# Four residual graph layers on 100,000 nodes: first-level messages in columns, third norm moved beside the second level, full-width products

## The diff under test

- Level A: the message of an isolated row was formed in row layout (subtract x and the bias from the result, multiply by the factor, turn to columns). Now the down product is multiplied in columns by the factor, which TensorE spreads over the columns (8 small products per block) and ScalarE copies to SBUF. The blocks' rows are taken in halves instead of pairs. The level's slots start one slot earlier and the level has one step less.
- The third norm of isolated rows (bias, square, sum, root, reciprocal, scaling, store to t4) leaves level A. During level B the rows are loaded again from t3, one block for every two chunks, and stored to t4.
- Products and transposes of the levels that used 64 rows or columns of the array use 128. The message buffers are zeroed once.
- 46 dense blocks instead of 44 come ahead of the isolated ones, none instead of 4 among them, and 54 instead of 52 after them. 8 instead of 14 blocks of the widened copy of x are made before the chain starts.

```diff
@@ -34,9 +34,9 @@
-EXT_EARLY = 14
-DENSE_FIRST = 44
-DENSE_MIXED = 4
+EXT_EARLY = 8
+DENSE_FIRST = 46
+DENSE_MIXED = 0
@@ -376,7 +378,7 @@
-        SECOND = list(itertools.accumulate(int(a.stage == 1) for a in REAL))
+        SECOND = list(itertools.accumulate(int(a.stage == 1 and not a.iso) for a in REAL))
@@ -614,13 +630,10 @@
-                        for to, frm in in_two(blocks(t2_d[E:2 * E, :])[a.b], n_view(h2_r[a.b % 2][:, :])):
+                        for to, frm in in_pairs(blocks(t2_d[E:2 * E, :])[a.b], h2_r[a.b % 2]):
...
-                        for to, frm in in_two(blocks(t3_d[E:2 * E, :])[a.b], n_view(x2_r[a.r3][:, :])):
-                            sp.dma_start(to, frm).then_inc(s1_sem[a.b % 2], 16)
-                        sp.wait_ge(Cn["rows2"], SECOND[a.n])
-                        for to, frm in in_two(blocks(t4_d[E:2 * E, :])[a.b], n_view(x3_r[a.r3][:, :])):
+                        for to, frm in in_pairs(blocks(t3_d[E:2 * E, :])[a.b], x2_r[a.r3]):
@@ -931,12 +974,21 @@
                                 for h in range(2):
-                                    mm = T.matmul(run.cols[h * D:h * D + D, k * R:(k + 1) * R], xs_rows[a.b % 4][:, 2 * k + h, 0:D],
+                                    mm = T.matmul(run.cols[h * D:h * D + D, k * R:(k + 1) * R], xs_rows[a.b % 4][:, k + 4 * h, 0:D],
                                                   ident[0:R, 0:R], start=True, stop=True)
...
                         mm.then_inc(Cn["rowsT"], 1)
+                        if a.iso and a.stage == 0:
+
+                            at_least(pe, LA["facT"], a.b)
+                            for k in range(4):
+                                for h in range(2):
+                                    mm = T.matmul(bank[0][h * D:h * D + D, k * R:(k + 1) * R],
+                                                  xs_rows[a.b % 4][:, k + 4 * h, D + 1:D + 2].to_broadcast([R, D]),
+                                                  ident[0:R, 0:R], start=True, stop=True)
+                            mm.then_inc(LA["fac"].sem, 1)
                     a = unit(run, n)
@@ -977,31 +1029,25 @@
-            def tiles_to_cols(dst, src, width=128):
+            def tiles_to_cols(dst, src):
                 for k in range(TC):
-                    mm = turn(dst[0:width, k * R:(k + 1) * R], src[:, k * 128:k * 128 + width], R, width)
+                    mm = turn(dst[:, k * R:(k + 1) * R], src[:, k * 128:(k + 1) * 128], R, 128)
                 return mm
...
                 for k in range(TC):
-                    mm = turn(dst[0:R, k * 128:k * 128 + D], src[0:D, k * R:(k + 1) * R], D, R)
+                    mm = turn(dst[0:R, k * 128:(k + 1) * 128], src[:, k * R:(k + 1) * R], 128, R)
                 return mm
-            def down_rows(dst, h, w, depth=128, width=D):
+            def down_rows(dst, h, w):
                 for k in range(TC):
-                    mm = T.matmul(dst[0:R, 128 * k:128 * k + width], h[0:depth, k * R:(k + 1) * R], w[0:depth, 0:width],
-                                  start=True, stop=True)
+                    mm = T.matmul(dst[0:R, 128 * k:128 * k + 128], h[:, k * R:(k + 1) * R], w[:, :], start=True, stop=True)
                 return mm
...
                 if c := behind(b, 1):
-                    k, p, q = c
-                    at_least(pe, LA["msg"], k + 1)
-                    at_least(pe, LA["agg"], 2 * k)
-                    tiles_to_cols(MT, m_r[p]).then_inc(LA["msgT"].sem, 1)
-                if c := behind(b, 2):
                     k, p, q = c
@@ -1046,7 +1092,7 @@
-                    T.matmul(HT[:, 0:CH], w_top[1][0:D, :], lxT[p][0:D, :], start=True, stop=True).then_inc(LB["up"].sem, 1)
+                    T.matmul(HT[:, 0:CH], w_top[1][:, :], lxT[p][:, :], start=True, stop=True).then_inc(LB["up"].sem, 1)
@@ -1094,7 +1140,7 @@
-                    down_rows(AT, agg[p], g_out, D + 1, D + 1).then_inc(LE["aggT"].sem, 1)
+                    down_rows(AT, agg[p], g_out).then_inc(LE["aggT"].sem, 1)
@@ -1125,9 +1171,9 @@
-                        to, tile = OT[0:R, 128 * i:128 * i + D], slice(i * R, (i + 1) * R)
-                        T.matmul(to, lhid2[p][:, tile], w_dn[2][:, 0:D], start=True, stop=False)
-                        mm = T.matmul(to, l_in[q][:, tile], x_dn[:, 0:D], start=False, stop=True)
+                        to, tile = OT[0:R, 128 * i:128 * i + 128], slice(i * R, (i + 1) * R)
+                        T.matmul(to, lhid2[p][:, tile], w_dn[2][:, :], start=True, stop=False)
+                        mm = T.matmul(to, l_in[q][:, tile], x_dn[:, :], start=False, stop=True)
@@ -1171,8 +1217,12 @@
                         A.activation(xT[a.b3][:, :], run.cols[:, 0:CH], ACT.Copy).then_inc(Cn["xT"], 1)
+                        if a.iso and a.stage == 0:
+                            at_least(act, LA["fac"], a.b + 1)
+                            at_least(act, LA["msg"], a.b - 1)
+                            A.activation(a_fac[a.b % 2][:, :], bank[0][:, 0:CH], ACT.Copy).then_inc(LA["facT"].sem, 1)
                     a = unit(run, n - 5)
-                    if a and a.stage == 1:
+                    if a and a.stage == 1 and not a.iso:
                         act.wait_ge(Cn["ssum2"], SECOND[a.n])
@@ -1498,17 +1562,11 @@
-                        at_least(dve, LA["msg"], a.b - 1)
-                        at_least(dve, iso_sem0[a.b % 2], 32 * (a.b // 2))
+                        at_least(dve, iso_sem0[a.b % 2], 64 * (a.b // 2))
...
-                        V.tensor_tensor(n_view(h0_r[a.b % 2][:, :]), n_view(run.rows[a.b2][0:R, :]), xs_rows[a.b % 4][:, :, 0:D],
-                                        ALU.subtract).then_inc(Cn["h0"], 1)
-                        dve.wait_ge(Cn["h0"], a.b + 1)
-                        V.tensor_tensor(n_view(h0_r[a.b % 2][:, :]), n_view(h0_r[a.b % 2][:, :]), row_bias(0, TB),
-                                        ALU.subtract).then_inc(Cn["h0b"], 1)
...
-                        at_least(dve, iso_sem1[a.b % 2], 96 * (a.b // 2))
+                        at_least(dve, iso_sem1[a.b % 2], 128 * (a.b // 2))
@@ -1576,6 +1632,10 @@
+                        if a.iso and a.stage == 0:
+                            at_least(dve, LA["facT"], a.b + 1)
+                            at_least(dve, LA["agg"], 2 * a.b - 2)
+                            V.tensor_tensor(a_msg[a.b % 2][:, :], product, a_fac[a.b % 2][:, :], ALU.mult).then_inc(LA["msg"].sem, 1)
@@ -1631,47 +1691,42 @@
...
-                if c := behind(b, 0):
-                    k, p, q = c
-                    dve.wait_ge(Cn["h0b"], k + 1)
-                    dve.wait_ge(Cn["info"], k + 1)
-                    at_least(dve, LA["msgT"], k - 1)
-                    V.tensor_tensor(by_tile(m_r[p][:, :]), by_half(h0_r[p][:, :]),
-                                    block_scalar(info_r[:, k * TB:(k + 1) * TB, 1]), ALU.mult).then_inc(LA["msg"].sem, 1)
-                if c := behind(b, 4):
+                if c := behind(b, 3):
...
-                if c := behind(b, 1):
+                if c := behind(b, 0):
...
-                    at_least(dve, LA["msgT"], k + 1)
+                    at_least(dve, LA["msg"], k + 1)
...
-                    V.tensor_tensor_scan(agg[p][0:D, :], l_k[q][0:D, :], MT[0:D, 0:CH], init, ALU.mult, ALU.add)\
+                    V.tensor_tensor_scan(agg[p][0:D, :], l_k[q][0:D, :], a_msg[p][0:D, :], init, ALU.mult, ALU.add)\
...
-                    V.tensor_tensor_scan(agg[p][D:128, :], l_k[q][D:128, :], MT[D:128, 0:CH], agg[p][0:D, CH - 1:CH],
+                    V.tensor_tensor_scan(agg[p][D:128, :], l_k[q][D:128, :], a_msg[p][D:128, :], agg[p][0:D, CH - 1:CH],
@@ -1733,8 +1786,28 @@
+            def third(k):
+                for step, b in third_steps(k):
+                    if step == "y":
+                        dve.wait_ge([F["ld0"], F["ld1"]][b % 2], 32 * (b // 2) + 32)
+                        at_least(dve, F["rows"], b)
+                        V.tensor_tensor(n_view(y_r[:, :]), n_view(x2_r[b % 2]), row_bias(2, TB), ALU.add).then_inc(F["y"], 1)
+                    if step == "ssum":
+                        dve.wait_ge(F["sq"], b + 1)
+                        at_least(dve, F["std"], b)
+                        V.tensor_reduce(ss_b[:, :], n_view(sq_b[:, :]), AX_X, ALU.add).then_inc(F["ssum"], 1)
+                    if step == "rows":
+                        dve.wait_ge(F["std"], b + 1)
+                        V.reciprocal(rs_b[:, :], sd_b[:, :]).then_inc(F["rstd"], 1)
+                        dve.wait_ge(F["rstd"], b + 1)
+                        at_least(dve, [F["st0"], F["st1"]][b % 2], 32 * (b // 2))
+                        V.tensor_tensor(n_view(x3_r[b % 2]), n_view(y_r[:, :]), spread(rs_b[:, :], TB), ALU.mult)\
+                         .then_inc(F["rows"], 1)
+
...
-            lagged_slots(slot_b, 5)
+            lagged_slots(slot_b, 5, third)
+            for r in range(2):
+                dve.wait_ge([F["st0"], F["st1"]][r], 32 * len(range(r, NI, 2)))
```

(59 more changed lines are left out.)

65 lines of the change are left out of this document (35 added, 30 removed).

## What the kernel has to compute

```python
h = relu(x @ W1 + b1) @ W2                       # level 0 (GCN), level 1 is alike with edge weights
norm = dinv[src] * dinv[dst]
out  = segment_sum(norm[:, None] * h[src], dst) + dinv**2 * h + b2   # the self loop is the second term
x1 = layernorm(x  + level0(x))                   # x: 100000 x 64; 25000 edges, sorted by dst
x2 = layernorm(x1 + level1(x1))                  # hidden 128; convolution, relu, convolution
x3 = layernorm(x2 + gat(x2))                     # softmax over a node's incoming edges, plus bias
x4 = layernorm(x3 + mlp([x3, segment_sum(mlp([x3[src], x3[dst], edge_attr]), dst)]))
```

## The kernel as it stood

| | |
|---|---|
| median of 3 runs | 3154.1 us (3152.27 to 3154.79) |
| the profiled execution: own time, span | 3156.02 us, 3154.2 us |
| busy, share of the span: PE, DVE, ACT, POOL | 75%, 64%, 44%, 68% |
| mean granted TensorE clock, of full speed | 0.801 |
| DMA | 325.17 MB, mean 103 GB/s |
| chain that ended last | POOL 44%, issue 20%, DVE 15%, PE 9%, DMA 7% |

### Profiler output for the unedited kernel

How to read it: one execution, slowest core, us unless ns; L and a number is a source line. 1 busy time by engine, 2 the same in 40 slices (tenths; PEclk the granted TensorE clock), 3 DMA queues, 4 the chain that set the end, 5 groups by cost and what they waited for, 6 DMA issues and landing times.

```text
span 3154.2 us, 38824 instructions
## 1 busy us (share of the span) xinstructions
PE 2371.4 (75%) x10432; PEld 1265.5 (40%) x10432; DVE 2022.3 (64%) x4003; ACT 1380.8 (44%) x2530; POOL 2153.0 (68%) x1658
## 2 busy tenths in 40 slices
PE   0789999918777748999788886999477476666665
PEld 0334444404444425666444443444244333333332
DVE  4356788808999975555499995787699643333332
ACT  2566677705444431222255555777333132323232
POOL 5677877778666208888588746888232378888887
PEclk9889999958888865555689988999776587777777
DMA  7896422223656453444344443444356522222221
GB/s 221 263 293 180 96 58 55 46 39 68 142 123 143 112 113 77 98 98 99 66 101 114 104 103 76 107 102 100 78 140 152 136 65 54 54 54 59 54 54 25
DMA packets 591991, 325.17 MB, mean 103 GB/s; under 512 B 507881, under 2 KB 553061, under 8 KB 591778
## 3 DMA queue, kind: packets, MB, share of 16 engines
q1 hardware_dynamic: 518177, 276.01, 34.1%
q0 software_dynamic: 73600, 46.68, 8.6%
HBM read 190.77 MB, written 130.70 MB: 102 GB/s over the span
## 4 chain that ended last, share of the span: by engine, by line
POOL 44%; issue 20%; DVE 15%; PE 9%; DMA 7%; SPq 4%; ACT 1%; DVEq 0%; ACTq 0%; POOLq 0%
POOL g_row L782 28%; POOL x_with_info L789 8%; POOL out_rows L789 7%; DMA x_with_info<-wide 3%; DVE rT L1579 2%; PE bank L969 2%; DVE ss L1498 2%; PE pair L949 2%; DMA l_b<-t_x 1%; DVE x_r L1560 1%; SPq L685 1%; PE bank L887 1%; PE pair L887 1%; DMA g_row<-t_x,gidx 1%; SPq L547 1%
## 5 line engine op out<-in xcount | busy, mean ns | idle before, releaser
L782 POOL DMA_INDIRECT g_row<-t_x,gidx x600 | 800.5, 1334 | 350.6 <-issue 180.9
L1188 ACT ACTIVATE hid<-pair,b_up 128x1000 f32<-128x1000 f32 x375 | 406.2, 1083 | 68.1 <-PE pair L950 67.2
L969 PE MATMUL bank<-hid,w_dn 128*64 128x500 f32 x750 | 421.3, 645 | 0.0
L970 PE MATMUL bank<-hid,w_dn 128*64 128x500 f32 x750 | 421.3, 645 | 0.0
L782 POOL DMA_INDIRECT g_row<-x_with_info,src_i x200 | 266.5, 1332 | 116.8 <-DVE h_r L1504 59.0
L949 PE MATMUL pair<-xT,w_top 64*128 64x500 f32 x550 | 335.6, 693 | 13.1 <-ACT hid L1188 10.7
L782 POOL DMA_INDIRECT g_row<-in_x,dst_i x200 | 262.1, 1310 | 112.7 <-issue 65.7
L950 PE MATMUL pair<-xT,w_bot 64*128 64x500 f32 x550 | 335.9, 693 | 0.0
L782 POOL DMA_INDIRECT g_row<-t_h,gidx x200 | 260.3, 1302 | 94.8 <-issue 85.1
L789 POOL DMA_INDIRECT out_rows<-n_r,fidx x200 | 251.9, 1260 | 63.2 <-issue 60.7
L789 POOL DMA_INDIRECT x_with_info<-info_r,sidx x200 | 240.9, 1204 | 60.9 <-issue 60.9
(11 more groups left out here) (251 smaller groups left out, 5348.5 us busy)
## 6 DMA issues: line engine op xcount, KB each, us to landing
x_in<-in_x_cols SPq DMA_DIRECT2D x100, 250.0 KB
x_with_info<-wide SPq DMA_DIRECT2D x50, 476.0 KB
wide<-in_x SPq DMA_DIRECT2D x50, 448.0 KB
out_rows<-x_r SPq DMA_DIRECT2D x100, 224.0 KB
l_k<-keep_row SPq DMA_DIRECT2D x150, 125.0 KB
t_x<-x_r SPq DMA_DIRECT2D x75, 224.0 KB
l_a<-t_x SPq DMA_DIRECT2D x150, 112.0 KB
l_k<-on_row SPq DMA_DIRECT2D x50, 250.0 KB
```

Of the source, the lines that this page charges most:

```text
L782: return g.indirect_dma_start(out=to, out_offset=None, in_=table, in_offset=bass.IndirectOffsetOnAxis(ap=index[:, tile:tile + 1], axis=0), ...
L969: T.matmul(run.down[0:D, 0:CH], w_dn[a.stage][:, 0:D], hid[a.b2][:, 0, :], start=True, stop=True)
L970: T.matmul(run.down[D:128, 0:CH], w_dn[a.stage][:, 0:D], hid[a.b2][:, 1, :], start=True, stop=True)\
L1188: A.activation(hid[a.b2][:, :, :], run.up[a.b2][:, :, 0:CH], ACT.Relu, bias=b_up[:, a.stage:a.stage + 1]).then_inc(Cn["hid"], 1)
```

## On the chip

Run time went down by 1.6%.

The changed kernel takes 3106.6 us (median, 3103.36 to 3109.43) against 3154.4 us: ratio 0.9843, 95% interval 0.9823 to 0.9864. That is 48 us faster; 94 us were forecast, and 3106.6 us lies inside the range.

A forecast was written before the change was run, and what follows sets the result against it. VectorE was taken to pace level A, then VectorE and GpSimd's gathers about equally. Sum: 3154 - 95 (level A) - 8 (earlier gathers) - 10 (level B) + 19 (level C) = about 3060 us, range 3020 to 3115.

The forecast's parts named there:

- Level A would run at VectorE's remaining work or the gathers' pace, 13.5 us a block: Level A: after the change VectorE and GpSimd's gathers limit it about equally at 13.5 us a block, 95 us saved.
- its chain of waits between engines: Level A, slower side: waits between engines limit it, so that it brings only 60 us instead of 95.
- Level A had 17 to 18 us a block to come down from: Level A before the change: 19 blocks in 350 us, some 17 to 18 us each, with VectorE setting the pace.
- Each VectorE pass taken off a block would count in full: Level A: seven VectorE passes fewer and one more at 683 ns, 4.1 us a block, plus about 1.3 us for mixed dense blocks.
- Full width would lift TensorE's clock: Level B: full-width products lift TensorE's clock from 0.50, as the dense chain using both array halves has 1.00.
- The way to the slower side: Level B's clock stays at 0.50, 50 chunks get 100 us longer; with level A bringing only 60 us, about 3195 us.
- Level B would gain 10 us and absorb the third norm: Level B: runs at the gathers' pace, 1.6 us each, 10 us saved; VectorE, busy 55%, has room for the third norm.
- Two dense blocks fit in the idle time before level A, two cost 19 us in level C: Two blocks are free in the dense chain's idle 640 to 660 us; two cost busy VectorE 19 us in level C.
- An earlier start, 8 us: Start of level A: the earlier start may bring the gathers forward by 8 us.
- Nothing from level D on: From level D to the end: a forecast difference of 0 us.

## Looking back

### Why the prediction was right in its direction and twice too large

The kernel got 48 us faster (3154.4 to 3106.6 us), where 94 us were forecast. The main cause of the shortfall is level A, the stage that pushes gathered source rows through the dense chain beside the first level's aggregation. It was to give 95 us and gave 24, because a wait of TensorE and VectorE for each other held it at 15.4 us a block of 1000 rows; with that wait taken out, it gave 68.

- **Level A would run at VectorE's remaining work or the gathers' pace, 13.5 us a block: wrong, and the step that failed.** VectorE did set the pace before (busy 236 of 250 us), and its work did fall (to 187 of 250). The next limit was neither of the two that were priced but a round trip between TensorE and VectorE, about 15.4 us a block. TensorE waited 4.0 us in each block, ahead of four products, until VectorE had emptied the bank that they write; VectorE reached that step only behind the down product of the slot before, and waited for TensorE in turn. Putting those four products behind the chain's in TensorE's order, with no work changed, made level A 44 us shorter and the kernel 3066.6 us. The same move in the kernel before brought nothing (3156.0 us, ratio 1.0016), so the round trip was no limit there. The forecast had named "its chain of waits between engines" only as a way to the slower side.
- **Level A had 17 to 18 us a block to come down from: wrong, too much.** That was 19 blocks in a window of 350 us, but the window reached some 38 us past the last of these passes. Over the level's steps it was 16.8 us a block, and 14.5 between two blocks with no dense block mixed in; such blocks alone got no faster with the change (15.4 us). Without the round trip level A ran at 13.8 us a block, about as forecast, and was still only 68 us shorter than before.
- **Each VectorE pass taken off a block would count in full: wrong, by part.** The forecast counted four full-size passes for the third norm of the isolated rows, and the trace of the kernel before has three and a small one, so its 4.1 us a block for the norm and the message should have been 3.4. With only the messages moved to columns level A took 492.4 us against 493.9. The third norm taken out was worth 14.8 us there, not the 56 us of its passes (some 2.25 us a block with the small one, 25 blocks). All of the 14.8 lay in the level's end, behind its last gather; leaving out the norm but keeping a store in its place still cost 9.0 us against no store. Taking the four mixed dense blocks out was worth 8 us in level A, not 33: the gathers in the kernel before were done 24 us sooner, but 15.5 of these went into the level's end, where VectorE waited 15.4 us more for stores to land. The new products that spread the factor were left out of the sum without a reason; with 2 of the 8 left, which leaves most of the factor unset, level A was 21 us shorter, so they lie on the round trip.
- **Full width would lift TensorE's clock: right.** Level B is the second level's first convolution. With most of its products on 64 rows or columns of the array TensorE was busy 198 of 200 us there at clock 0.50; full width alone gave 0.84. The way to the slower side (the clock stays low, 100 us more) did not happen.
- **Level B would gain 10 us and absorb the third norm: half right.** Full width alone gave 12.9 us in level B (358.2 to 345.3). But the gathers came at 1.636 us each, not 1.60, against 1.659 before; the rest came off the level's end. And the norm is not free there: with it the gathers got longer, from 1.336 to 1.401 us each, and the level 13.7 us. That term was missing from the sum; VectorE's idle time was the wrong thing to look at, since the gathers, which GpSimd issues one after another, are the limit.
- **Two dense blocks fit in the idle time before level A, two cost 19 us in level C: right and oversized.** Level C, the second level's second convolution, grew by 8 us when only the dense blocks were moved in the kernel before, and by 14 between the changed kernel with its dense blocks back in their old places and without that.
- **An earlier start, 8 us: right, undersized.** Level A's first gather came 17 us earlier. All kernels with 8 early blocks of the widened copy have it at 662 to 666 us, all with 14 at 677 to 682 us. That the early blocks are the cause is not shown: no kernel changed them alone.
- **Nothing from level D on: wrong.** 14 us came off there. Full width alone brought 10 us, but without full width 12 remained; some 6 us can be scatter between executions, and the cause of the rest is open.

The misses that raise the time (71 us in level A, 12 in level B) were partly paid back by the others (9 at the start, 14 in level C, 14 behind): 83 - 37 = 46 us, the distance from 3060 to 3106.6. That the time lies inside the forecast's range of 3020 to 3115 us is luck: with the two misses alone it would be 3143. So is it that 3066.6 us, without the round trip, comes close to 3060: level A is then still 27 us over its forecast.

### What to carry to other kernels

When the engine that sets the pace loses work, the next limit need not be another engine's busy time: look in the timeline, in one period, for two engines that wait for each other in turn, and measure the length of that circle. Waits that cost nothing while a third thing is the limit (4 us a block here, in the list of waits before the change) are the first suspects afterwards, and the order of instructions on the in-order engine may remove them without changing any work. Work moved into the idle time of one engine must also be priced for what it does to the engine that sets the pace there. A level also has an end, from its last gather to the next level's first (104 us of 470 here), with limits of its own: work that costs no pace can lengthen it, and a window that reaches into it makes a block look slower than it is.

### What the runs showed of the hardware

- TensorE's clock. In level B of the kernel before, products one after another, most of them on 64 rows or columns of the array (the down products had all 128 rows, with 64 moving columns), left the granted clock at 0.50, the level of 1.2 GHz, for more than 300 us with TensorE busy 99% (308.2 of 310 us from 1200 us on); the same products at full width had 0.84 at 63% busy. In the dense chain, where two half-size products run side by side in the two halves of the array, it was 1.00. The Trainium skill, "TensorE: Matmul & The Clock Gate", Part 1, says that the clock is throttled by default and that activity releases it. By that rule level B before the change should have run at full clock; the measurement decides: 99% busy time did not raise it there. Which of the widened products raises it was not separated.
- Columns did not price the small products at the low clock. In level B before the change, 1200 to 1400 us, a product with 64 moving columns took as long as one with 125, so the 512 columns more of full width, which the forecast's worst case priced at 2 us a chunk, need not have cost that (no run has full width at the low clock, so the cost itself is not shown):

```profile
L887 PE MATMUL bank<-ident,agg 64*125 64x64 f32 x120 | 33.0, 426 | 0.0
L887 PE MATMUL bank<-ident,m_r 125*64 125x125 f32 x120 | 31.1, 415 | 0.0
```

- A gather's issue is not of constant length. It took 1.30 us on average in level C, with VectorE busy 95%, 1.36 us in level B before, 1.40 us with the third norm beside it, and its median is 1.27 us in every level of these, but 1.33 us in level B before. VectorE's busy share by itself does not explain that; which of the norm's passes and transfers lengthens it was not separated.
